# Reordering the tail of a one-core audio block: router weights, normalising and expert layers in another order

**Trace summary.** The page is one execution under the profiler, slowest core; times in us unless marked ns, Lnnn a source line. Parts: engine busy times, 40 slices in busy tenths (PEclk is TensorE's granted clock), DMA queues, the critical chain, the costliest instruction groups (busy, mean ns, idle before and its releaser), DMA issues.

```text
span 673.6 us, 21769 instructions
## 1 busy us (share of the span) xinstructions
PE 643.7 (96%) x9776; PEld 392.7 (58%) x9776; DVE 554.6 (82%) x1070; ACT 531.6 (79%) x785; POOL 19.5 (3%) x22
## 2 busy tenths in 40 slices
PE   6899999989999999999999999999999999995997
PEld 5656566555555556555665555655556466653765
DVE  3767999979998889979996899899978898874552
ACT  1587978997799769987998789977995799944452
POOL 1001020000100000000100000001000000010000
PEclk9999999999999999999999999999999999996896
DMA  5000000000000000000000000000000000000000
GB/s 214 1 1 3 2 2 2 2 2 2 3 2 3 2 2 2 2 2 2 2 3 2 2 3 2 2 2 3 2 2 2 2 2 2 3 2 0 2 17 17
DMA packets 3500, 5.51 MB, mean 8 GB/s; under 512 B 2256, under 2 KB 2768, under 8 KB 3280
## 3 DMA queue, kind: packets, MB, share of 16 engines
q1 hardware_dynamic: 2976, 2.73, 1.3%
q10 hardware_dynamic: 432, 1.40, 0.6%
HBM read 3.60 MB, written 0.52 MB: 6 GB/s over the span
## 4 chain that ended last, share of the span: by engine, by line
PE 63%; ACT 27%; DVE 8%; issue 1%; DMA 1%; POOL 0%; SPq 0%; DVEq 0%; ACTq 0%; POOLq 0%
PE ps L1071 42%; ACT D L327 21%; PE ps L1091 4%; DVE D L328 3%; ACT A L382 3%; PE ps L1046 3%; PE ps L1054 3%; PE ps L1061 2%; PE ps L1010 2%; PE ps L1194 2%; PE ps L1079 1%; ACT AT L388 1%; PE ps L1145 1%; DMA xc<-x_t 1%; PE ps L1157 1%
## 5 line engine op out<-in xcount | busy, mean ns | idle before, releaser
L1071 PE MATMUL ps<-D,hot 128*32 128x256 f32 x8192 | 463.4, 381 | 4.1 <-DVE D L328 2.5
L1071 PEld LDWEIGHTS ps<-D,hot 128*32 128x32 f32 x8192 | 257.9, 110 | 192.8 <-issue 27.7
L327 ACT ACTIVATE D<-qn,neg_x 128x1024 f32<-128x1024 f32 x211 | 224.6, 1145 | 28.8 <-PE ps L1071 28.7
L327 ACT ACTIVATE D<-xc,neg_x 128x1024 f32<-128x1024 f32 x204 | 218.8, 1158 | 29.2 <-PE ps L1071 22.0
L328 DVE TENSOR_SCALAR D<-xc,neg_x 128x1024 f32<-128x1024 f32 x308 | 208.4, 748 | 3.1 <-PE ps L1071 2.4
L328 DVE TENSOR_SCALAR D<-qn,neg_x 128x1024 f32<-128x1024 f32 x301 | 203.6, 747 | 4.6 <-PE ps L1071 4.1
L382 ACT ACTIVATE A<-ps,neg_xw 128x128 f32<-128x128 f32 x128 | 45.1, 374 | 10.7 <-PE ps L1071 10.6
L702 DVE TENSOR_TENSOR V<-ps,row 128x512 f32<-128x512 f32 x32 | 20.6, 685 | 13.3 <-PE ps L1054 13.2
L1091 PE MATMUL ps<-AT,V 128*64 128x128 f32 x256 | 27.6, 295 | 0.3 <-ACT AT L388 0.3
L382 ACT ACTIVATION_READ_ACCUMULATOR A<-ps,neg_xw 128x1 f32 x128 | 27.5, 215 | 0.0
L1079 PE MATMUL ps<-const,A 128*128 128x128 f32 x128 | 22.7, 305 | 4.1 <-DVE A L687 4.1
(11 more groups left out here) (143 smaller groups left out, 348.9 us busy)
## 6 DMA issues: line engine op xcount, KB each, us to landing
const<-cols SPq DMA_DIRECT2D x1, 1035.0 KB, 10.5
const<-cols ACTq DMA_DIRECT2D x1, 640.0 KB, 6.4
xc<-x_t SPq DMA_DIRECT2D x1, 520.0 KB, 8.9
row<-rows ACTq DMA_DIRECT2D x1, 512.0 KB, 7.8
out<-D SPq DMA_DIRECT2D x4, 128.0 KB, 2.0
xc<-x_t SPq DMA_DIRECT2D x2, 130.0 KB, 6.7
xc<-x_t SPq DMA_DIRECT2D x1, 260.0 KB, 8.2
row<-rows ACTq DMA_DIRECT2D x1, 213.0 KB, 4.6
```

Of the source, the lines that this page charges most:

```text
L327: return nc.scalar.activation(dst, qn[S % 2][:, :, b, :], ACT.Relu, bias=minus_x)
L1071: ins = nc.tensor.matmul(R(S)[32 * g:32 * g + 32, hd, :], hot[:, hd, at:at + 32], D[:, n % SLOTS, g, hd * GC:(hd + 1) * GC], start=False, ...
```

**Starting point.**

| | before |
|---|---|
| median of 3 executions | 673.55 us (673.36 to 675.3) |
| the profiled execution | 675.38 us, span 673.6 us |
| busy: PE, DVE, ACT | 643.7, 554.6, 531.6 us |
| end of the last set of distances (line 1071) | 606.95 us |
| end of the last `mix` (line 1091) | 630.07 us |
| end of the last third layer (line 1194) | 670.77 us |

**Computes.**

```python
h = tok(x)                            # strided depthwise conv, norm over (T, C), prelu: (16, 128, 64)
h = h + attn(layernorm(h))            # L1-distance attention, 8 heads, gate, output matrix fan
h = h + ffn(layernorm(h))

def attn(x):                          # per batch row, heads h, width 64
    q, vf, vb = split(x @ wqv.T + bias)
    a[s, t, h] = -sum_w |q[s, h, w] - x[t, w] * wk[h, w]| / 8
    a = softmax over s of (a with one extra row of zeros)
    o = sum over heads of (a @ vf + a^T @ vb)
    return x + (o * sigmoid(1.702 * o)) @ fan.T + fan_b

def ffn(x):                           # 6 experts, best 2 of each token
    p = softmax(relu(x @ rw1 + rb1) @ rw2 + rb2)
    w = softmax(top2(p))
    h1 = relu(x @ w1[e] + b1[e]); h2 = relu(h1 @ w2[e] + b2[e])
    return sum over the two chosen e of w[e] * (h2 @ w3[e] + b3[e])
```

**Patch.** The order of instructions on three engines is changed; no matrix multiplication is added or taken away, and one relu goes from VectorE to ScalarE. On TensorE `transpose_x2(1)` and `first_layer(0)` go ahead of the last set of distances; the transposes of the last group's attention alternate with other expert and router work; `second_layer(0)` and `spread_weights(0)` stand ahead of most of `mix`, and in the loop second layers run two units ahead of the third layer's turn and first layers four. On VectorE `gated_last(0)` and `router_weights(0)` come first in the tail, `normalise` no longer stands behind `first_relu(0)`, which ScalarE now does, and `router_weights` of parts 1 and 2 come earlier. On ScalarE the order of the reading operations follows.

```diff
--- before.py
+++ after.py
@@ -250,7 +250,6 @@
 
         UNITS = [(c, m) for c in range(len(CHUNKS)) for m in range(NE // 2)]
         CHUNK_PART = (0, 0, 1, 2)
-        DVE_UNITS = 3
 
         def n_of(G):
             return next(n for n, b in enumerate(EARLY) if b.start <= BG * G < b.stop)
@@ -492,41 +491,42 @@
                             last_square(1)
                         if k == 13:
                             router_exp(0, 2)
+            gate_last(0)
+            first_relu(0)
+            save_x2t(1)
             exps(NG - 1, 0)
+            router_hidden(1)
             exps(NG - 1, 1)
-            save_x2t(1)
-            gate_last(0)
+            save_cwt(0)
             exps(NG - 1, 2)
             exps(NG - 1, 3)
-            save_at(NG - 1, 0)
-            save_at(NG - 1, 1)
-            router_hidden(1)
-            save_at(NG - 1, 2)
-            save_at(NG - 1, 3)
-            save_cwt(0)
             router_exp(1, 1)
+            for j in range(4):
+                save_at(NG - 1, j)
+            router_exp(1, 2)
+            second_relu(0)
             gate_last(1)
+            first_relu(3)
+            second_relu(1)
             for u in range(len(UNITS)):
-                second_relu(u)
-                if DVE_UNITS <= u + 3 < len(UNITS) and u < 6:
-                    first_relu(u + 3)
+                if u + 2 < len(UNITS):
+                    second_relu(u + 2)
                 if u == 0:
-                    router_exp(1, 2)
+                    last_square(2)
+                if u + 4 < len(UNITS):
+                    first_relu(u + 4)
+                if u == 0:
+                    save_cwt(1)
                 if u == 1:
-                    last_square(2)
-                if u == 3:
-                    save_cwt(1)
                     save_x2t(2)
+                if u == 2:
+                    router_hidden(2)
                 if u == 4:
-                    router_hidden(2)
+                    router_exp(2, 1)
                 if u == 5:
-                    router_exp(2, 1)
+                    router_exp(2, 2)
                 if u == 6:
-                    router_exp(2, 2)
-                if u == 8:
                     save_cwt(2)
-                if 6 <= u < 9:
-                    first_relu(u + 3)
 
         @block.vector
         def _(dve):
@@ -954,39 +954,38 @@
                         if k == 14:
                             last_variance(1)
             second_scale(1)
-            first_relu(0)
+            gated_last(0)
             router_weights(0)
             normalise(NG - 1, 0)
             first_relu(1)
             normalise(NG - 1, 1)
+            router_in(1)
             first_relu(2)
             normalise(NG - 1, 2)
             normalise(NG - 1, 3)
-            gated_last(0)
-            router_in(1)
             router_probabilities(1)
+            router_ranks(1)
+            router_weights(1)
+            weigh(0)
             gated_last(1)
-            router_ranks(1)
-            weigh(0)
             add_residual(2)
             norm_mean(LATE[2])
             norm_centre(LATE[2], late_centred[2])
             weigh(1)
-            router_weights(1)
             last_variance(2)
+            second_scale(2)
             weigh(2)
-            second_scale(2)
             weigh(3)
             finish(0)
+            router_in(2)
             weigh(4)
+            router_probabilities(2)
+            router_ranks(2)
             weigh(5)
-            router_in(2)
-            router_probabilities(2)
+            router_weights(2)
             weigh(6)
             finish(1)
-            router_ranks(2)
             weigh(7)
-            router_weights(2)
             weigh(8)
             weigh(9)
             finish(2)
@@ -1316,6 +1315,10 @@
                             pe.wait_ge(at_ready, 4 * (S - 1) + 3)
                             pe.wait_ge(h_ready[1], 1)
                             project_v(S, 1, (side(S, 1), side(S, 2)))
+                        if k == 14:
+                            pe.wait_ge(v_ready, 2 * NG)
+                            transpose_x2(1)
+                            first_layer(0)
                 if S == 0:
                     pe.wait_ge(xw_ready[1], 1)
                     linear_part(1, (0, 1))
@@ -1328,48 +1331,48 @@
                 elif S + 1 < NG:
                     pe.wait_ge(v_ready, 2 * S + 2)
                     linear_part(S + 1, (0, 4, 1, 5, 2, 6, 3, 7))
-            pe.wait_ge(v_ready, 2 * NG)
-            transpose_x2(1)
-            first_layer(0)
             transpose_cw(0)
+            first_layer(1)
+            router_first(1)
             transpose_a(NG - 1, 0)
-            first_layer(1)
+            router_second(1)
             transpose_a(NG - 1, 1)
-            router_first(1)
             first_layer(2)
+            pe.wait_ge(cwt_ready[0], 2)
+            pe.wait_ge(logit_read[1], 1)
+            second_layer(0)
             transpose_a(NG - 1, 2)
             transpose_a(NG - 1, 3)
-            router_second(1)
-            for j in range(4):
+            mix(NG - 1, 0)
+            pe.wait_ge(at_ready, 4 * NG - 2)
+            pe.wait_ge(pick_ready, 1)
+            spread_weights(0)
+            for j in range(1, 4):
                 mix(NG - 1, j)
-            pe.wait_ge(cwt_ready[0], 2)
-            pe.wait_ge(logit_read[1], 1)
-            pe.wait_ge(pick_ready, 1)
+            first_layer(3)
+            second_layer(1)
+            project_y(2)
             for u in range(len(UNITS) + 1):
-                if u < len(UNITS):
-                    second_layer(u)
-                    if 3 <= u + 3 < len(UNITS) and u < 6:
-                        first_layer(u + 3)
+                if u + 2 < len(UNITS):
+                    second_layer(u + 2)
+                if u + 4 < len(UNITS):
+                    first_layer(u + 4)
                 if u:
                     third_layer(u - 1)
-                if u < len(UNITS):
+                if 0 < u < len(UNITS):
                     spread_weights(u)
                 if u == 0:
-                    project_y(2)
-                if u == 2:
                     pe.wait_ge(h_ready[2], 1)
                     transpose_cw(1)
-                if u == 3:
+                if u == 1:
                     pe.wait_ge(cwt_ready[1], 2)
                     transpose_x2(2)
-                if u == 4:
+                if u == 2:
                     router_first(2)
-                if u == 5:
+                if u == 3:
                     router_second(2)
-                if u == 8:
+                if u == 6:
                     transpose_cw(2)
-                if 6 <= u < 9:
-                    first_layer(u + 3)
 
 
 def _pack(inputs):
```

**Estimate beforehand.** The prediction took a ladder between engines, not one engine, to bound the kernel behind the last set of distances. Its terms, 5 + 0.8 + 1.3 - 1.5 = 5.6 us gained, gave 668.0 us, range 664.5 to 672.0.

**Outcome.** Change in run time: +1.9%.

The kernel became slower: 686.11 us (median of 4) against 673.45 us, a ratio of 1.0187 with a 95% interval of 1.0171 to 1.0203. The profiled execution took 686.05 us at a span of 684.3 us, 10.7 us more than before, and no matmul was added. Medians take in every execution; the ratios and their intervals leave out executions that took over 1.5% more than the fastest of the same kernel.

The account below looks back on a forecast made before the run.

Parts of the forecast that it names:

- Step 1, the ladder ahead of `mix`: Between the last distances and `mix`: normalising follows the exponentials, so `mix` ends near 625 us instead of 630, winning 5 us.
- A smaller term: Last set of distances: it ends 1.1 us later, as two transposes and one first layer go ahead of it.
- Step 2, "behind `mix` TensorE is nearly full either way": Behind `mix`: TensorE nearly full in either order; gains of 0.8 and 1.3 us, against a loss of about 1.5 us.
- 0.8 us off for two pieces moved ahead: Behind `mix`: one second layer and one spread are moved ahead, a gain of about 0.8 us.
- 1.3 us off for waits for router weights: Behind `mix`: the remaining waits for router weights give 1.3 us (4.4 less 3.1).
- 1.5 us on for second layers that are missing in the last two units: Last two units: no second layer left to fill the wait for `weigh`, costing about 1.5 us at clock 0.5.
- Step 3, the cost of a wait: Expert loop: waits entered the sum at their own length, such as 1.3 us gained and about 1.5 us lost.
- the forecast number: Whole kernel: the gain summed from all terms, 5.6 us.
- The named way to a slower kernel: At the end: late square and starved end drop the clock some ten microseconds earlier, adding about 8 us, to 676; slower 0.06.

**Why the prediction was wrong.**

The forecast was 668.0 us (664.5 to 672.0) and faster with a chance of 0.87; measured were 686.11 us, 1.9% slower.

**The main cause.** The new order leaves TensorE idle once for 3.02 us in the expert loop, and that wait costs 12 us, because in it TensorE's granted clock falls from 1.00 (2.4 GHz) to 0.50 (1.2 GHz) at 630 us and stays there for the remaining 54 us. With the wait taken away, by moving two steps of VectorE ahead of one multiplication, the median went from 686.11 to 674.11 us and the span from 684.3 to 672.0 us. With the wait kept and useless matmuls in it the kernel was 9.3 us faster (676.78 us). With the wait kept and eight useless matmuls behind it the clock returned and the span was 673.1 us (median 677.92 us). And the kernel before, held idle for 2.7 us at 645 us, took 688.76 us, 15.1 us more.

The wait is not the only way to lose the clock. Without it, two of ten executions still took 686 and 688 us; what made the clock fall in those was not traced and stays open.

**Step 1, the ladder ahead of `mix`: right, and undersized.** The prediction said that `normalise` stood behind relus that wait for TensorE, and that the new order would end `mix` near 625 us instead of 630 us. It ended at 619.95 us, 10.1 us earlier; 1.9 us of that had arisen before 600 us, where the two kernels do the same, so the new order won 8.2 us where 5 us were forecast. Much of the rest is the clock: I carried the 0.50 of this stretch over as if it belonged to it, but it had fallen at 611.4 us, behind a 3.06 us idle time of TensorE, and in the new order no wait there is longer than 1.3 us. `mix` then took 4.2 us at clock 1.00 where it had taken 5.7 us. A smaller term was right: the last set of distances ended 1.1 us later than it would have, as put.

**Step 2, "behind `mix` TensorE is nearly full either way": this is the step that failed.** The prediction took the rest of the old kernel, 40.7 us, and moved it forward, with 0.8 us off for two pieces moved ahead, 1.3 us off for waits for router weights, and 1.5 us on for second layers that are missing in the last two units. It took 61.5 us. The corrections were argued from the waits of the old order; no wait of the new order was looked for. The one that mattered was to be read from the diff: TensorE asks for the transpose of part 2 directly behind the second spread, and VectorE makes part 2 only after the multiplication that waits for that spread, so that multiplication (0.69 us), a sum, a variance, GpSimd's root (1.01 us) and a scale run one after another with nothing for TensorE to do. Before, two units of matmuls stood between the two. The 1.5 us for the missing second layers at the end was sized well: the last waits of TensorE for VectorE are 1.18, 0.85 and 0.85 us, where they were 0.59 and 0.85 us.

**Step 3, the cost of a wait.** Waits were charged at their own length. In this loop that holds only while the clock stays: the 3 us wait cost 12 us. With the long wait gone, the clock still fell at 646 us where it had fallen at 663 us, and holding it with ten useless matmuls brought the median from 674.11 to 668.10 us (span 672.0 to 662.9 us). With the clock held in the loop in both orders the new one is 3.6 us faster by the medians. By the spans, less what had arisen before 600 us, it is 5.6 us. That this is the forecast number is luck: 7.3 us were won up to the end of `mix`, partly by the clock, and behind `mix` the new order took 39.9 us against 38.2 us, where the sum had it a little shorter. So a gain was there and was more than given back.

**The named way to a slower kernel** was a clock that falls some ten microseconds earlier than at 663 us, which would end at 676 us. That was the right kind, but mis-sized, and with another trigger, a late square on ScalarE and a starved end: the fall came 33 us earlier, in a wait for VectorE and GpSimd. The forecast gave "slower" a chance of 0.06, although in the trace of the kernel before the clock falls behind one 3.06 us wait and then stays at 0.50 for 17 us, until `mix`.

The Trainium skill, page "TensorE: Matmul & The Clock Gate", Part 1, says that the throttled state is the default and that activity releases it. By that rule a burst must bring the clock back, and the trace agrees: 0.66 in the 5 us stretch of the burst, 1.00 in the next. But the table in that section of the Trainium skill calls the state with the full clock "Busy/warm", and here TensorE's records fill 4.76 to 5.00 us of every 5 us from 635 to 670 us at 0.50, without a return; the measurement decides, and in this loop a full row of busy time did not bring the clock back.

**What to carry to other kernels.**

When matmuls stand ahead of a result of another engine, follow that result back on every engine in its written order: a short chain queued behind an operation that itself waits for TensorE is a hole of TensorE's, whatever its busy share says. Read the granted clock stretch by stretch and charge a hole with what the clock does behind it: if the work that follows does not bring it back, half of the speed of all that follows is at stake, and a few useless dense matmuls in the hole, or one reordered step, can be worth more than a well packed order (9.3 and 12.0 us here). Where the clock is seen to fall and return in the old kernel, find out which idle time came before the fall and which work brought it back before reusing any duration from there. Before two profiled executions are compared, see whether they are level at a point that the change cannot have touched (here they were 1.9 us apart), and look at the mean clock of the other executions, as a trace shows only one.

**What the runs showed of the hardware that was not expected.**

- The clock was lost quickly and regained only by some work. It fell in or just behind idle times of 2.7 to 3.1 us in three kernels: at 611.4 us in the kernel before, 0.4 us behind the end of the wait; 2.4 us into the wait of the changed one; and less than half a microsecond into the forced hold. Dense work brought it back: `mix` (128 rows, back to back) about 4 us after its start in the kernel before, the burst of eight matmuls about 3 us after its start. The expert loop (64 or 36 rows in all but a few matmuls) did not in 54 us of the changed kernel, 35 of them at full busy time.
- Whether short waits are enough stays open. Waits of 0.51 and 0.70 us, 2 us apart, came ahead of the fall at 646 us in the kernel without the long wait, and with useless matmuls in these and the later waits the clock stayed at 1.00 in the profiled execution. But in the kernel with the burst the same two waits came at 648.4 and 650.2 us and the clock stayed at 1.00 until 661 us.
- A fall without an idle time was seen too: in the old order with useless matmuls in its last waits, the mean clock from 235 to 240 us was 0.66, although TensorE was busy 5.00 of 5 us there and in the three stretches ahead; from 240 us on it was 1.00 again. Why is open.
- The stretch ahead of `mix` is near the edge too: the clock held there in the profiled execution of the changed kernel, but in that of the kernel with the filled wait, whose waits there are the same (1.3 us at most), it was 0.66 on average from 615 to 620 us and back at 1.00 within `mix`.
- Executions of one kernel differ by this. The reordered kernel without the long wait took 668.69 us at a mean clock of 0.985 and 672.2 to 674.2 us at 0.977 to 0.980; two of its ten executions took 686 and 688 us at 0.954 and 0.951.
